# A four-layer decoder on eight cores: the first transposes put ahead of the clock-keeping products, and dense expert work, mixes and stores reordered in the last stage

## The diff under test

One step is moved at the start: the transposes of stream 0 come ahead of the 22 products, and these products no longer wait for the first weights, only for the constants that they multiply. Near the end, dense expert 5 of stream 3 and the bias products of units 4 to 7 come ahead of the first routed tile (expert 5 and units 5 to 7 stood behind the last tile before, unit 4 behind `tile_turn:4`); the three mixes stand ahead of `expert_down:7.3` rather than behind it; and the stores are issued in the order 0, 1, 2, 3 rather than 2, 1, 0, 3. The same work is done in all.

```diff
--- before.py
+++ after.py
@@ -105,7 +105,7 @@
 ORDER = """
-warm:22 input_turn:0 rows:0 rows:1 zero_rows:0 first_q:0.0 q:0.0 k:0.0 lengths:0.0 zero_rows:3 first_q:0.1 zero_rows:1
+input_turn:0 warm:22 rows:0 rows:1 zero_rows:0 first_q:0.0 q:0.0 k:0.0 lengths:0.0 zero_rows:3 first_q:0.1 zero_rows:1
 zero_rows:2 max:0.0 max:0.1 shift:0.0 input_turn:1 q:0.1 scores:0.0 k:0.1 lengths:0.1 rows:2 input_turn:2 exp:0.0
 shift:0.1 first_q:0.2 key_masks max:0.2 max:0.3 v:0.0 shift:0.2 shift:0.3 warm:15 q:0.2 k:0.2 scores:0.1 input_turn:3
 exp:0.1 turn:0.0 turn:0.1 exp:0.2 lengths:0.2 recip:0.0 scale:0.0 pv:0.0 recip:0.1 scale:0.1 pv:0.1 v:0.2 add:0.1
@@ -188,16 +188,16 @@
...
-stats:10.1 ctx_turn:7.3 max:7.0 back:1 back:2 exp:6.6 exp:6.7 pv:6.4 store:2 recip:6.4 store:1 residual:6.3 v:7.0
-scores:7.0 back_turn:6.4 pv:6.5 scale:6.4 k:7.1 back_turn:6.5 out_turn:6.4 recip:6.5 store:0 turn:6.6 rstd:10.2
-norm_turn:10.1 out_turn:6.5 scale:6.5 residual:6.4 pv:6.6 residual:6.5 turn:6.7 exp:7.0 max:7.1 back_turn:6.6
-norm:10.2 add:6.4 q:7.1 out_turn:6.6 store:3 pv:6.7 turn:7.0 back_turn:6.7 residual:6.6 shift:7.0 scores:7.1 add:6.5
...
+stats:10.1 ctx_turn:7.3 max:7.0 back:1 back:2 store:0 store:1 store:2 store:3 exp:6.6 exp:6.7 pv:6.4 recip:6.4
+residual:6.3 v:7.0 scores:7.0 back_turn:6.4 pv:6.5 scale:6.4 k:7.1 back_turn:6.5 out_turn:6.4 recip:6.5 turn:6.6
+rstd:10.2 norm_turn:10.1 out_turn:6.5 scale:6.5 residual:6.4 pv:6.6 residual:6.5 turn:6.7 exp:7.0 max:7.1
...
@@ -208,18 +208,18 @@
...
-gates_turn:3 add_bias:2 expert_down:4.3 gate_bias:3 add_bias:3 tile_turn:0 tile_turn:1 tile_up:0 tile_turn:2 tile_up:1
-tile_turn:3 tile_up:2 tile_down:0 tile_fetch:4 tile_turn:4 give:0 gate_bias:4 add_bias:4 tile_up:3 tile_down:1
...
-give:15 tile_up:18 tile_down:16 give:16 tile_down:17 give:17 tile_down:18 give:18 gate_bias:5 add_bias:5 expert_up:5.3
-gate_bias:6 expert_down:5.3 add_bias:6 expert_up:6.3 gate_bias:7 expert_down:6.3 add_bias:7 expert_up:7.3
-expert_down:7.3 mix:0 mix:1 mix:2
+gates_turn:3 add_bias:2 expert_down:4.3 gate_bias:3 add_bias:3 gate_bias:4 add_bias:4 expert_up:5.3 gate_bias:5
+add_bias:5 expert_down:5.3 gate_bias:6 add_bias:6 gate_bias:7 add_bias:7 tile_turn:0 tile_turn:1 tile_up:0 tile_turn:2
+tile_up:1 tile_turn:3 tile_up:2 tile_down:0 tile_fetch:4 tile_turn:4 give:0 tile_up:3 tile_down:1 tile_fetch:5
...
+tile_turn:17 give:13 tile_up:16 tile_down:14 tile_fetch:18 tile_turn:18 give:14 tile_up:17 tile_down:15 give:15
+tile_up:18 tile_down:16 give:16 tile_down:17 give:17 tile_down:18 give:18 expert_up:6.3 expert_down:6.3 expert_up:7.3
+mix:0 mix:1 mix:2 expert_down:7.3
...
@@ -696,13 +696,16 @@
                     i.then_inc(ring.filled(step), 1)
                 h_now = {}
-                waited_first = waited_layer0 = False
+                waited_ones = waited_first = waited_layer0 = False
                 for step in steps:
                     kind = step[0]
-                    if kind not in ("input_turn", "zero_rows") and not waited_first:
+                    if kind == "warm" and not waited_ones:
+
+                        pe.wait_ge(ones_set, 5)
+                        waited_ones = True
+                    if kind not in ("input_turn", "zero_rows", "warm") and not waited_first:
                         pe.wait_ge(first_weights_in, 16)
-                        pe.wait_ge(ones_set, 5)
                         waited_first = True
                     if kind in ("q", "k", "v", "ffn_up") and step[:2] not in (("q", 0), ("k", 0), ("v", 0)) \
                             and not waited_layer0:
```

More of the change, by code:

```diff
@@ L195 @@
[L195 to L199, removed]
@@ L200 @@
-stats:11.0 v:7.3 max:7.6 rstd:11.0 recip:7.3 add:7.2 out_turn:7.2 scale:7.3 max:7.7 shift:7.6 add:7.3 pick:0
+stats:10.1 ctx_turn:7.3 max:7.0 back:1 back:2 store:0 store:1 store:2 store:3 exp:6.6 exp:6.7 pv:6.4 recip:6.4
+residual:6.3 v:7.0 scores:7.0 back_turn:6.4 pv:6.5 scale:6.4 k:7.1 back_turn:6.5 out_turn:6.4 recip:6.5 turn:6.6
+rstd:10.2 norm_turn:10.1 out_turn:6.5 scale:6.5 residual:6.4 pv:6.6 residual:6.5 turn:6.7 exp:7.0 max:7.1
+back_turn:6.6 norm:10.2 add:6.4 q:7.1 out_turn:6.6 pv:6.7 turn:7.0 back_turn:6.7 residual:6.6 shift:7.0 scores:7.1
@@ new lines @@
+add:6.5 recip:6.6 scale:6.6 stats:10.2 shift:7.1 recip:6.7 scale:6.7 add:6.6 exp:7.1 max:7.2 out_turn:6.7 add:6.7
+max:7.3 stats:10.3 rstd:10.3 shift:7.2 shift:7.3 ctx_turn:7.2 norm_turn:10.2 residual:6.7 turn:7.1 q:7.2 k:7.2
+recip:7.0 pv:7.0 norm:10.3 res:10.3 pv:7.1 v:7.1 res:10.2 exp:7.2 scale:7.0 k:7.3 back_turn:7.0 v:7.2 scores:7.2
+out_turn:7.0 turn:7.2 back_turn:7.1 norm_turn:10.3 max:7.4 exp:7.3 res:10.1 residual:7.0 out_turn:7.1 pv:7.2 q:7.3
+recip:7.1 scale:7.1 shift:7.4 residual:7.1 back_turn:7.2 add:7.0 max:7.5 turn:7.3 recip:7.2 add:7.1 scale:7.2
@@ L201 @@
+shift:7.5 stats:11.0 v:7.3 max:7.6 rstd:11.0 recip:7.3 add:7.2 out_turn:7.2 scale:7.3 max:7.7 shift:7.6 add:7.3 pick:0
 stats:11.1 exp:7.4 recip:7.4 scale:7.4 norm:11.0 recip:7.5 pick:1 scale:7.5 shift:7.7 add:7.4 pv:7.3 scores:7.3
@@ L210 @@
 tile_fetch:0 tile_fetch:1 tile_fetch:2 tile_fetch:3 expert_down:2.3 expert_down:3.3 gate_bias:2 expert_up:4.3
-gates_turn:3 add_bias:2 expert_down:4.3 gate_bias:3 add_bias:3 tile_turn:0 tile_turn:1 tile_up:0 tile_turn:2 tile_up:1
-tile_turn:3 tile_up:2 tile_down:0 tile_fetch:4 tile_turn:4 give:0 gate_bias:4 add_bias:4 tile_up:3 tile_down:1
-tile_fetch:5 tile_turn:5 give:1 tile_up:4 tile_down:2 tile_fetch:6 tile_turn:6 give:2 tile_up:5 tile_down:3
-tile_fetch:7 tile_turn:7 give:3 tile_up:6 tile_down:4 tile_fetch:8 tile_turn:8 give:4 tile_up:7 tile_down:5
@@ L215 @@
[L215 to L219, removed]
@@ new lines @@
+tile_turn:5 give:1 tile_up:4 tile_down:2 tile_fetch:6 tile_turn:6 give:2 tile_up:5 tile_down:3 tile_fetch:7
+tile_turn:7 give:3 tile_up:6 tile_down:4 tile_fetch:8 tile_turn:8 give:4 tile_up:7 tile_down:5 tile_fetch:9
+tile_turn:9 give:5 tile_up:8 tile_down:6 tile_fetch:10 tile_turn:10 give:6 tile_up:9 tile_down:7 tile_fetch:11
+tile_turn:11 give:7 tile_up:10 tile_down:8 tile_fetch:12 tile_turn:12 give:8 tile_up:11 tile_down:9 tile_fetch:13
+tile_turn:13 give:9 tile_up:12 tile_down:10 tile_fetch:14 tile_turn:14 give:10 tile_up:13 tile_down:11 tile_fetch:15
@@ L223 @@
+tile_turn:15 give:11 tile_up:14 tile_down:12 tile_fetch:16 tile_turn:16 give:12 tile_up:15 tile_down:13 tile_fetch:17
+tile_turn:17 give:13 tile_up:16 tile_down:14 tile_fetch:18 tile_turn:18 give:14 tile_up:17 tile_down:15 give:15
+tile_up:18 tile_down:16 give:16 tile_down:17 give:17 tile_down:18 give:18 expert_up:6.3 expert_down:6.3 expert_up:7.3
+mix:0 mix:1 mix:2 expert_down:7.3
 """
```

## What the kernel has to compute

```python
# x, ctx: (128, 64, 128) float32. Four layers, each self-attention (L0, L1, L2 causal),
# cross-attention to ctx, and a feed-forward part
x = _L0_xattn_ref(x, ctx, ...)   # 16 heads of 8, FFN 128-128-128, post-norm
x = _L1_xattn_ref(x, ctx, ...)   # 16 heads of 64, FFN 128-512-128, post-norm
x = _L2_xattn_ref(x, ctx, ...)   # 16 heads of 8, rope, FFN 128-512-128, pre-norm
x = _L3_xattn_ref(x, ctx, ...)   # 16 heads of 8, pre-norm, then a mixture of experts:

def _fuse_moe(x, ln_g, ln_b, rw, rb, fc1_w, fc1_b, fc2_w, fc2_b):    # E = 8 experts, K = 2
    h = _ln(x, ln_g, ln_b)
    vals, idx = jax.lax.top_k(h @ rw.T + rb, K)
    gates = jax.nn.softmax(vals, axis=-1)
    hf = h.reshape(N, D)
    h1 = gelu(einsum('nd,efd->enf', hf, fc1_w) + fc1_b[:, None, :])  # D = 128, DFF = 512
    eo = einsum('enf,edf->end', h1, fc2_w) + fc2_b[:, None, :]
    gathered = eo[idx_f, jnp.arange(N)[:, None], :]
    return x + (gathered * gates_f[..., None]).sum(axis=1).reshape(x.shape)
```

## Where the time went without the edit

| | before |
|---|---|
| median of 3 runs | 578.85 us |
| profiled execution, time | 577.48 us |
| profiled execution, span of the slowest core (core 3) | 575.7 us |
| spans of the eight cores | 572.9 to 575.7 us |
| busy share of the span: TensorE, VectorE, ScalarE, GpSimd | 91%, 76%, 58%, 43% |
| mean granted clock of TensorE, by core | 0.990 to 0.994 |
| TensorE busy in 510 to 515 us, 515 to 520 us (core 3) | 1.37, 4.72 us |
| granted clock in 510 to 515 us, 515 to 520 us (core 3) | 1.00, 0.66 |
| TensorE busy in 555 to 560, 560 to 565, 565 to 570, 570 to 576 us | 5.00, 4.51, 3.51, 0.00 us |
| last `tile_down` ends in the chain; `back` transfers issued | 554.95 us; from 559.27 us |
| last DMA issues, four stores | from 571.82 us, 1.96 us for the four |

### One profiled run, no edit

One profiled execution on the slowest core, in us unless ns is written; L12 is line 12 of the kernel. 1 busy time (PEld: TensorE's weight loads), 2 busy tenths in 40 slices (PEclk: granted clock), 3 DMA queues, 4 the chain that ended last, 5 costly groups with the idle time before them and its releaser, 6 DMA issues. The chain is left out here.

```text
span 575.7 us, 18798 instructions; the slowest of 8 cores (572.9 to 575.7 us)
## 1 busy us (share of the span) xinstructions
PE 526.5 (91%) x7494; PEld 415.5 (72%) x7494; DVE 435.5 (76%) x1081; ACT 335.6 (58%) x703; POOL 249.2 (43%) x354
## 2 busy tenths in 40 slices
PE   3889889999999999999999999899989987979994
PEld 2556556686878787787886767678866776869984
DVE  2998888878877966886865989995888899825752
ACT  1477686554535335353443548678888884728752
POOL 0245646512110302230469975738734543524550
PEclk9999899999999999999999999999999999999999
DMA  7353002000002000000000412210000000121212
GB/s 215 83 131 149 17 24 93 2 3 2 2 1 67 2 1 3 2 3 2 1 2 2 147 39 75 85 48 2 1 3 3 3 3 2 34 58 44 71 47 79
DMA packets 12229, 22.31 MB, mean 39 GB/s; under 512 B 2616, under 2 KB 9152, under 8 KB 11440
## 3 DMA queue, kind: packets, MB, share of 16 engines
q1 hardware_dynamic: 11152, 19.05, 11.2%
q0 software_dynamic: 992, 2.06, 1.1%
HBM read 18.52 MB, written 3.88 MB: 39 GB/s over the span
## 5 line engine op out<-in xcount | busy, mean ns | idle before, releaser
L1690 POOL TENSOR_SCALAR rstd<-stat 128x2 f32<-128x2 f32 x52 | 11.8, 227 | 216.5 <-DVE stat L1263 215.7
L1133 ACT ACTIVATE pT<-work 128x512 f32<-128x512 f32 x128 | 69.0, 597 | 53.5 <-PE work L864 52.7
L1398 DVE TENSOR_REDUCE top<-sc 128x16 f32<-128x1024 f32 x64 | 76.4, 1217 | 9.6 <-PE sc L842 6.5
L1411 DVE TENSOR_TENSOR probs<-sc,top 128x1024 f32<-128x1024 f32 x64 | 77.5, 1216 | 1.4 <-PE work L864 1.0
L1124 ACT ACTIVATE probs<-probs 128x1024 f32<-128x1024 f32 x64 | 66.9, 1055 | 12.6 <-DVE probs L1411 12.2
L864 PE MATMUL work<-const,probs 128*128 128x128 f32 x512 | 67.8, 276 | 4.2 <-ACT probs L1124 3.8
L1714 POOL TENSOR_SCALAR rows_out<-raw,stat,rstd 128x128 f32<-128x128 f32 x88 | 70.2, 807 | 2.4
L864 PEld LDWEIGHTS work<-const,probs 128*128 128x128 f32 x512 | 56.2, 141 | 11.5 <-ACT probs L1124 6.1
L757 PE MATMUL work<-hT,w_sb 128*128 128x256 f32 x192 | 48.2, 383 | 0.0
L1314 DVE TENSOR_SCALAR keys<-work,col 128x256 f32<-128x256 f32 x64 | 30.8, 483 | 22.9 <-PE work L757 22.8
L1079 ACT ACTIVATE keys<-work,col 128x256 f32<-128x256 f32 x64 | 30.2, 475 | 28.6 <-PE work L757 28.5
(11 more groups left out here) (190 smaller groups left out, 1149.8 us busy)
## 6 DMA issues: line engine op xcount, KB each, us to landing
w_sb<-weights SPq DMA_DIRECT2D x9, 512.0 KB, 4.4
w_sb<-weights SPq DMA_DIRECT2D x2, 1024.0 KB, 8.1
w_sb<-weights SPq DMA_DIRECT2D x1, 2048.0 KB, 9.1
row<-rows SPq DMA_DIRECT2D x1, 1344.0 KB, 9.4
w_sb<-weights SPq DMA_DIRECT2D x1, 1280.0 KB, 5.7
xs<-no_rows SPq DMA_DIRECT2D x4, 315.9 KB, 3.8
c_tok<-xs SPq DMA_DIRECT2D x19, 66.5 KB, 1.9
probs<-ys SPq DMA_DIRECT2D x3, 256.0 KB, 3.3
```

Of the source, the lines that this page charges most:

```text
L1133: nc.scalar.activation(pT[:, u % 2, 4 * half:4 * half + 4, :], bank, ACT.Copy)\
L1398: nc.vector.tensor_reduce(top[:, u % 2, :].rearrange("p (g j) -> p g j", g=RG), shift_operands(u)[0], X_AXIS, ALU.max).then_inc(max_done, 1)
L1411: nc.vector.tensor_tensor(probs4, S4, top4, ALU.subtract).then_inc(scores_read, 1)
```

## Expected

The prediction took TensorE, the busiest engine, as the bound and counted its closed idle time: 3.4 us at the start plus 6 to 8 us at gap and end, about 10 us, giving 568.8 us, range 565.5 to 573.5.

## On the chip

New time over old: 0.9833, so faster.

| | before | changed |
|---|---|---|
| median of 5 runs | 578.32 us | 570.32 us |
| ratio, 95% interval | | 0.9833 [0.9807, 0.9859] |
| span of the slowest core, profiled | 575.7 us (core 3) | 568.5 us (core 4) |
| spans of the eight cores, profiled | 572.9 to 575.7 us | 563.0 to 568.5 us |
| middle core's span, median over runs | 574.7 us | 564.15 us |

Faster by 1.7%. The middle core is the median of the eight spans of one run; for before it is taken over the 12 runs that went with the first four experiments. In some executions the clock of one die's cores is held down throughout (one of the changed kernel took 637.84 us); ratios and core spans leave those out. The middle core gained 10.5 us, the slowest only 8.8: the cores now lie further apart.

A forecast was written before the change was run, and what follows sets the result against it.

The forecast's parts named there:

- The start: At the kernel's start: first projections begin near 9 us rather than at 12.47, so about 3.4 us come off.
- The wait for the first tile's rows: Ahead of the first tile: some 5.6 us of inserted work is free as far as it fills idle TensorE; 1 to 4 regained.
- a core with the short wait: Ahead of the first tile: core 0 waits only 0.60 us, had 2 us in hand; the slowest core will be like it.
- The end: Last tile to last mix: about 11 us remain of 16.9; three stores issued early save some 1.4 us.
- the way to a loss: Near the end: mixes ahead of the last dense sum wait for returned rows on VectorE; it ends at about 580 us.
- The sum: Slowest core: 3.4 us for the start, 6 to 8 us for gap and end; together about 10 us, 568.8 us.

The follow-up runs named there:

- the first four experiments: Start alone; last stage alone; changed kernel with mixes and stores put back; changed kernel with expert 5 put back: 575.17; 571.43 and 569.73; 571.41; 572.05 us.

## Looking back

### Why the prediction was right, and where it was not

The prediction was 568.8 us with a range of 565.5 to 573.5, against 578.85 us before; measured were 570.32 us against 578.32, a ratio of 0.9833 [0.9807, 0.9859].

**The main cause.** TensorE is the busiest engine and its work did not change (526.5 and 525.4 us busy). The time came from waits that ended on something the waiting work did not need, or that other work could have filled, and from work taken out of the end. With only the start changed, the middle one of the eight cores lost 2.9 us (574.7 to 571.8). With only the last stage changed it lost 7.7 us (to 567.0). Both together gave 10.5 us (564.15): the two parts add. Where they lie, by the median of the eight cores in one profiled execution of each kernel (us):

| kernel | first tile's transposes | last tile ends | last VectorE operation ends | span |
|---|---|---|---|---|
| before | 513.2 | 553.3 | 570.1 | 574.2 |
| only the start changed | 510.6 | 551.0 | 567.8 | 571.9 |
| changed, but expert 5 and the bias products put back | 510.6 | 551.0 | 565.3 | 567.8 |
| changed, but mixes and stores put back | 513.1 | 551.4 | 561.8 | 565.8 |
| changed | 512.2 | 550.5 | 561.6 | 564.1 |

**The start: the mechanism right, 2.9 us rather than 3.4.** The forecast was that the first projections start near 9 us rather than at 12.47 us, since stream 0 is there at 4.1 us and the 22 clock-keeping products need no weights. They start at 9.28 us on the slowest core and at 9.0 us by the median of the cores. But 12.47 us was one late core: by the median they had started at 11.9 us, so 2.8 us were to be had. Nothing later gave the gain back: the kernel with the start alone measured 575.17 us, ratio 0.9933 [0.9904, 0.9961].

**The wait for the first tile's rows: the mechanism right, its worth too low.** The forecast was that moving expert 5 there is free as far as it fills the wait, that waits differ by core (3.63 us on one, 0.60 on another), and that a core with the short wait would be the slowest in the end and regain little: 1 to 4 us against 5.6 us inserted, so that the last tile ends 1.6 to 4.6 us later for the move. In fact it ended no later (550.5 us against 551.0 with the expert put back, within the scatter of executions), and behind it 3.0 us less remained. The long wait is more common than its absence: 4 of 8 cores had it in the kernel before, 7 with only the start changed, and 5 (4.3 to 4.6 us) with the expert put back and all else kept. Putting the expert back cost 3.5 us on the middle core and 2.7 us on the slowest one. Filling the wait with 34 products that nobody reads, instead of the expert, left the first tile's products at full clock (1.06 us for eight rather than 2.08), but brought only about 0.7 of these 3.5 us by the middle core, near the runs' scatter. At the end of the last tile the clock counts for more: a core that had waited took 40.0 to 41.1 us for the tiles, one that hardly waited or ran the 34 products 39.1 to 39.5. Another 0.9 us there nobody had forecast: with the bias products of unit 4 out of the first tiles, the tiles take 38.2 to 38.3 us. Work moved is still the larger part, since 2.7 us lie between the kernel with the 34 products and the changed one.

**The end: both numbers right, one path wrong.** From the last tile to the last VectorE operation the forecast was 11 us after 16.9, and it measured 11.3; the stores were to save 1.4 us and saved 1.6 (3.9 us to 2.3). But the 11 us were reckoned from two experts at 4.4 us each, with the three mixes beside the last products. The experts took 3.7 us each, and TensorE was done 7.4 us behind the last tile. The first mix started 7.8 us behind it, as the forecast had it for the returned rows; then came the mixes (2.8 us) and the last dense sum (0.7 us). That the total agrees is luck: products that end sooner made up for mixes that no longer lie beside them. Not foreseen either was how mixes and expert overlap. Mixes and stores brought 4.1 us while expert 5 was still at the end (571.8 to 567.7) and 1.4 us once it was gone (565.5 to 564.15), of which the traces show 0.6 us behind the last tile: with two experts left behind the last tile, the returned rows land at about the time when the dense sums are done, and in the changed kernel VectorE waits 3.66 us for them. With the mixes put back behind the dense sums, the last VectorE operation came 10.3 us behind the last tile, even sooner than in the changed kernel's 11.3, and from there to the end it took 3.9 us rather than 2.3. So once the expert is gone the mixes' wait for rows, which the forecast named as the way to a loss, costs about 1 us, and the stores carry what this part of the change brings. Mixes and stores were not tested apart.

**The sum: this step failed.** For the last stage the prediction listed 6.0 + 1.4 us at the end, 1 to 4 us at the wait, less 5.6 us inserted. That is 2.8 to 5.8 us, but "6 to 8" was written. The 2 us by which the core with the short wait ran ahead of the slowest are named in the text, but no term of the sum holds them. With the 3.4 us of the start, the terms as listed give 569.7 to 572.7 us, and the measured 570.32 us lies inside; the written 568.8 us lies 1.5 us below the measurement. Its nearness owes something to luck, since the start was taken 0.5 us too high and the wait too low. The term that was too small is the one at the wait: the forecast took a core with a short wait as the measure and had 1 to 4 us come back of 5.6 us, while by the median of the cores all of it came back. Taking the move away again cost the slowest core 2.7 us.

**What the middle core gained and the slowest did not.** The middle core gained 10.5 us, the slowest 8.8. The distance between the two rose from 1.55 us to 3.35 us. Before, a core whose TensorE came late to the wait for the tile's rows simply waited less (core 0 in the profile of before: 2 us late, 0.60 us of wait in place of 3.63). Such a core even ended sooner, as its rows were there no later and its clock had not fallen: core 0 at 573.7 us, the slowest core at 575.7. With the wait filled, lateness goes on to the end. In the changed kernel the tiles start at 510.6 to 512.4 us on five cores, which end at 563.0 to 564.1 us. They start at 515.4, 515.8 and 516.7 us on cores 6, 5 and 4, which end at 566.8, 567.6 and 568.5 us. Core 4 loses time at single places. One is TensorE's, between 35.6 and 38.1 us:

```profile
35.56 0.33 PE L790 MATMUL work<-w_sb,hT 128*64 128x64 f32 x3
38.13 0.57 PE L790 MATMUL work<-w_sb,hT 128*64 128x64 f32 x13 [2.24 <-issue]
```

The next is a stretch at the lower clock. First core 3, then core 4, by 5 us (after the stretch and its length: busy time of PE, PEld, DVE, ACT and POOL, then granted clock, DMA share and GB/s):

```profile
485.00:490.00 5.00, 5.00 (x29) 3.92 (x28) 4.13 (x16) 4.62 (x10) 4.02 (x4) 1.00 0.12 41
```

```profile
485.00:490.00 5.00, 3.63 (x13) 2.60 (x12) 4.52 (x18) 3.17 (x5) 2.39 (x3) 0.72 0.00 0
```

The 16 up products of the first two dense experts lie in it. Their rows in the timelines, first of core 3, then of core 4, then of core 6:

```profile
483.99 3.84 PE L1017 MATMUL work<-hT,w_sb 128*128 128x256 f32 x16 [0.65 <-ACT hT L1071]
```

```profile
487.33 5.33 PE L1017 MATMUL work<-hT,w_sb 128*128 128x256 f32 x16 [0.66 <-ACT hT L1071]
```

```profile
485.70 5.22 PE L1017 MATMUL work<-hT,w_sb 128*128 128x256 f32 x16 [0.65 <-ACT hT L1071]
```

These two places account, in this execution, for 2.24 and 1.5 us of the 5.5 us that core 4 ends behind core 3. Core 5 has the stop alone and core 6 the lower clock alone (0.66 in the same stretch). Which core is late changes from run to run: in the profiled execution of a second measurement of the changed kernel it was core 0, at 569.5 us with the others at 563.0 to 564.3, and its clock in the same stretch was 0.71. What starts the 2.24 us, and why the clock falls on some cores and not on others, was not tested and stays open.

### What to carry to other kernels

Look for waits whose reason the waiting work doesn't share (22 products waiting for weights that they don't multiply), and for waits that work now done at the very end could fill: here 2.9 and 3.5 us of 575. Two changes at the end that each look worth 4 to 6 us can share the same 3 us, so measure each on top of the other. Read a start or a wait on all cores before you price it: one core's row gave 3.4 us where the median gave 2.8. And a wait that many cores meet hides the late ones: once it is filled, the time of the slowest core falls less than that of the middle one.

### What the runs showed of the hardware that was not expected

On cores 4 and 5 of the changed kernel TensorE stood still for 2.2 us in the middle of a group of 16 products, before the fourth of them, with nothing in the profile to wait for; before the change core 3 had 0.73 us before the same product:

```profile
39.88 0.57 PE L787 MATMUL work<-w_sb,hT 128*64 128x64 f32 x13 [0.73 <-issue]
```

The place is fixed in the program, and the length changes by core and run. The Trainium skill, in "Runtime: NRT & Kernel Launch", section "Instruction fetch mechanics", says that each engine's instructions are fetched in blocks by a queue of its own and that the cost of crossing a block is mostly hidden. If this is such a crossing, it was not hidden here (2.24 us); no run showed that it is one.

The same 22 products take very different times on the eight cores of one execution: 3.94 to 4.88 us in the kernel before, where they start at 5.7 to 7.8 us, and 3.87 to 4.90 us in the changed one, where they start at 4.3 to 4.7 us. The granted clock reads 1.00 both on core 3, with 3.87 us, and on core 4, with 4.90 us. What sets the difference was not tested; their place does not, as the two ranges are alike.

A wait of 3.6 to 4.9 us of TensorE cost 0.9 to 2.0 us in the 39 us of products behind it, by the lower clock (granted 0.57 in 510 to 515 us on core 3 of the kernel with the start alone).
